# A mixture-of-experts layer on eight cores: three late experts converted to bf16 beside the expert blocks, and the shared expert's base added there

### Which function is being tuned?

```python
x = layernorm(x + attention(x))          # 16 heads, causal, rope
# feed-forward part; per core xf is 2048 x 1024, I = 4096, E = 8, K = 2
logits = relu(xf @ Wr1 + br1) @ Wr2 + br2
tg, ti = top_k(softmax(logits), 2)
tg = softmax(tg / 2)
out = silu(xf @ Ws1 + bs1) @ Ws2 + bs2   # shared expert, every token
for e in range(8):
    h = silu(xf @ We1[e] + be1[e]) @ We2[e] + be2[e]
    out = out + sum(tg * (ti == e)) * h  # two experts per token
y = layernorm(x + out)
```

### Which lines change?

Quarter 0 of expert 3's cast stays ahead of the scatter of token rows, and its other three come behind the scatter, before those of experts 4 and 5. (The casts count the shared expert as 0, so casts 1 to 5 are the experts 0 to 4.) The routed experts 5, 6 and 7 are now also cast, into a new DRAM tensor `wxl`, one quarter behind the fetches of each of the blocks 0 to 11. From block 14 on (`LATE_B`) fetches of a late expert read `wxl` and not the fp32 weights; before it they still read fp32. Block 14 first waits for all twelve quarters. The shared expert's half tiles are stored without their base; beside each of the blocks 0 to 15 one 128-row tile of `x2d` and of `acc` is loaded, added on VectorE and stored back.

```diff
--- before.py
+++ after.py
@@ -31,6 +31,7 @@
 NB = (2 * S + 8 * (BT - 1)) // BT
 
 EARLY = 5
+LATE_B = 14
 
 
 def build_nc():
@@ -61,7 +62,9 @@
     wrows = d["wr"].rearrange("e c p f -> (e c p) f")
     wsh = nc.dram_tensor("wsh", [8, 128, 8192], BF16).ap()
     wxe = nc.dram_tensor("wxe", [EARLY * 8 * 128, 8192], BF16).ap()
+    wxl = nc.dram_tensor("wxl", [(8 - EARLY) * 8 * 128, 8192], BF16).ap()
     wxev = wxe.rearrange("(e c p) f -> e c p f", c=8, p=128)
+    wxlv = wxl.rearrange("(e c p) f -> e c p f", c=8, p=128)
     x2d = nc.dram_tensor("x2d", [S, D], F32).ap()
     x2h = nc.dram_tensor("x2h", [S, D], BF16).ap()
     xs = nc.dram_tensor("xs", [NB * BT, D], BF16).ap()
@@ -80,7 +83,7 @@
     wqk_ld = [sem(f"wqk_ld{j}") for j in range(NCH)]
     wo_ld = sem("wo_ld")
     wr_ld = sem("wr_ld")
-    cast_done = [sem(f"cast_done{e}") for e in range(EARLY + 1)]
+    cast_done = [sem(f"cast_done{e}") for e in range(NE)]
 
     bq_sb = E(nc.sbuf_tensor("bq_sb", [128, 8], F32))
     bk_sb = E(nc.sbuf_tensor("bk_sb", [128, 8], F32))
@@ -130,7 +133,7 @@
     CONST_ALL = 16 * len(consts)
 
     def cast_quarter(pool, e, q):
-        dst = wsh if e == 0 else wxev[e - 1]
+        dst = wsh if e == 0 else wxev[e - 1] if e <= EARLY else wxlv[e - 1 - EARLY]
         pool.dma_start(out=dst[2 * q:2 * q + 2].rearrange("c p (f i) -> p c f i", i=1024),
                        in_=d["wr"][e][2 * q:2 * q + 2].rearrange("c p (f i) -> p c f i", i=1024)
                        ).then_inc(cast_done[e], 16)
@@ -704,6 +707,7 @@
         xg = [xT[:, i * 2048:(i + 1) * 2048] for i in range(2)]
         xbT = [xT[:, 4096 + i * 2048:4096 + (i + 1) * 2048] for i in range(2)]
         b2g = [xT[:, 8192 + i * 2048:8192 + (i + 1) * 2048].bitcast(F32) for i in range(2)]
+        mg = [xT[:, 12288 + i * 2048:12288 + (i + 1) * 2048].bitcast(F32) for i in range(2)]
         half = [misc[:, i * 512:(i + 1) * 512] for i in range(4)]
         xrow = [half[2].bitcast(BF16), half[3].bitcast(BF16)]
 
@@ -722,7 +726,9 @@
         pos_rdy = sem("pos_rdy")
         xrow_ld = [sem("xrow_ld0"), sem("xrow_ld1")]
         xrow_sc = [sem("xrow_sc0"), sem("xrow_sc1")]
-        base_ld = [sem("base_ld0"), sem("base_ld1")]
+        mg_ld = [sem("mg_ld0"), sem("mg_ld1")]
+        mg_rdy = sem("mg_rdy")
+        mg_st = sem("mg_st")
         acc_st = [sem("acc_st0"), sem("acc_st1")]
         h_mm = sem("h_mm")
         h_rdy = sem("h_rdy")
@@ -748,11 +754,6 @@
                         sp.wait_ge(xrow_sc[tt % 2], 32 * (tt // 2))
                     sp.dma_start(out=xrow[tt % 2], in_=x2h[tt * 128:(tt + 1) * 128, :]).then_inc(xrow_ld[tt % 2], 16)
 
-                def base(u):
-                    tt, dh = u // 2, u % 2
-                    sp.dma_start(out=half[u % 2], in_=x2d[tt * 128:(tt + 1) * 128, dh * 512:(dh + 1) * 512]
-                                 ).then_inc(base_ld[u % 2], 16)
-
                 def gx(b):
                     if b >= 2:
                         sp.wait_ge(xg_mm, 2 * (b - 1))
@@ -761,8 +762,6 @@
                                  ).then_inc(xg_ld[b % 2], 16)
 
                 sp.wait_ge(pos_rdy, 1)
-                base(0)
-                base(1)
                 for tt in range(NT):
                     row(tt)
                 for u in range(32):
@@ -774,12 +773,18 @@
                         sp.wait_ge(xrow_sc[0], 32 * 8)
                         sp.wait_ge(xrow_sc[1], 32 * 8)
                         gx(0)
-                    if u + 2 < 32:
-                        sp.wait_ge(acc_st[u % 2], 16 * (u // 2 + 1))
-                        base(u + 2)
+                for i in range(2):
+                    sp.wait_ge(acc_st[i], 16 * 16)
                 for b in range(NB):
                     if b + 1 < NB:
                         gx(b + 1)
+
+                    if b < NT:
+                        rows = slice(b * 128, (b + 1) * 128)
+                        if b > 0:
+                            sp.wait_ge(mg_st, 16 * b)
+                        sp.dma_start(out=mg[0], in_=x2d[rows, :]).then_inc(mg_ld[0], 16)
+                        sp.dma_start(out=mg[1], in_=acc[rows, :]).then_inc(mg_ld[1], 16)
                     for dh in range(2):
                         for t in range(2):
                             v = 4 * b + 2 * dh + t
@@ -787,17 +792,19 @@
                             sp.wait_ge(y_ev, v + 1)
                             sp.dma_start(out=hs[r0:r0 + 128, dh * 512:(dh + 1) * 512],
                                          in_=half[v % 4]).then_inc(y_st[v % 4], 16)
+                    if b < NT:
+                        sp.wait_ge(mg_rdy, b + 1)
+                        sp.dma_start(out=acc[b * 128:(b + 1) * 128, :], in_=mg[1]).then_inc(mg_st, 16)
                 for i in range(4):
                     sp.wait_ge(y_st[i], 16 * NB)
-                for i in range(2):
-                    sp.wait_ge(acc_st[i], 16 * 16)
+                sp.wait_ge(mg_st, 16 * NT)
 
             @blk.gpsimd
             def _(pool):
 
                 for c in range(8, 16):
                     pool.wait_ge(ws_ld[c], 16)
-                cast_expert(pool, 3)
+                cast_quarter(pool, 3, 0)
                 pool.wait_ge(pos_rdy, 1)
                 for tt in range(NT):
                     pool.wait_ge(xrow_ld[tt % 2], 16 * (tt // 2 + 1))
@@ -807,6 +814,8 @@
                                 ap=pos_i[:, n * 16 + tt: n * 16 + tt + 1], axis=0),
                             in_=xrow[tt % 2], in_offset=None).then_inc(xrow_sc[tt % 2], 16)
 
+                for q in range(1, 4):
+                    cast_quarter(pool, 3, q)
                 cast_expert(pool, 4)
                 cast_expert(pool, 5)
 
@@ -824,12 +833,16 @@
                     ).then_inc(b2_ld[b % 2], 16)
 
                 last_early = pool.to_reg(EARLY * 1024 - 1)
+                last_late = pool.to_reg((8 - EARLY) * 1024 - 1)
                 last_row = pool.to_reg(NE * 1024 - 1)
                 pool.wait_ge(h_mm, 96)
                 biases(0)
                 for i in range(1, EARLY + 1):
                     pool.wait_ge(cast_done[i], 64)
                 for b in range(NB):
+                    if b == LATE_B:
+                        for i in range(EARLY + 1, NE):
+                            pool.wait_ge(cast_done[i], 64)
                     for c in range(8):
                         if c < 4:
                             pool.wait_ge(h_mm, (96 if b == 0 else 128 + 32 * (b - 1)) + 8 * c + 8)
@@ -838,19 +851,23 @@
                         else:
                             pool.wait_ge(y_mm, 16 * (b - 1) + 4 * (c - 3))
 
+
                         pool.indirect_dma_start(
                             out=wpair(c), out_offset=None, in_=wxe,
                             in_offset=bass.IndirectOffsetOnAxis(ap=widx[:, b * 8 + c: b * 8 + c + 1], axis=0),
                             bounds_check=last_early, oob_is_err=False).then_inc(w_ld[c], 16)
                         pool.wait_ge(w_ld[c], 32 * b + 16)
                         pool.indirect_dma_start(
-                            out=wpair(c), out_offset=None, in_=wrows,
+                            out=wpair(c), out_offset=None, in_=wrows if b < LATE_B else wxl,
                             in_offset=bass.IndirectOffsetOnAxis(ap=widl[:, b * 8 + c: b * 8 + c + 1], axis=0),
-                            bounds_check=last_row,
+                            bounds_check=last_row if b < LATE_B else last_late,
                             oob_is_err=False).then_inc(w_ld[c], 16)
 
                     if b + 1 < NB:
                         biases(b + 1)
+
+                    if b < 4 * (NE - 1 - EARLY):
+                        cast_quarter(pool, EARLY + 1 + b // 4, b % 4)
 
             @blk.tensor
             def _(pe):
@@ -1071,8 +1088,10 @@
                                          col(EW, [1, NB]), ALU.mult, ALU.add).then_inc(rt, 1)
                 dve.wait_ge(rt, 33)
                 dve.tensor_tensor(col(EW, [1, NB]), col(EL, [1, NB]), col(EW, [1, NB]), ALU.add).then_inc(rt, 1)
-                dve.tensor_scalar_add(col(ET, [1, NB]), col(ET, [1, NB]), 65.0).then_inc(rt, 1)
-                dve.wait_ge(rt, 35)
+                dve.tensor_scalar_add(col(ET, [1, LATE_B]), col(ET, [1, LATE_B]), 65.0).then_inc(rt, 1)
+                dve.tensor_scalar_add(col(ET + LATE_B, [1, NB - LATE_B]),
+                                      col(ET + LATE_B, [1, NB - LATE_B]), float(64 - EARLY)).then_inc(rt, 1)
+                dve.wait_ge(rt, 36)
                 dve.scalar_tensor_tensor(bass.AP(widx, 0, [[NB * 8, 128], [8, NB], [1, 8]]),
                                          col(EW, [1, NB], [0, 8]), 1024.0, grid(16, [0, NB], [1, 8]),
                                          ALU.mult, ALU.add).then_inc(rt, 1)
...
@@ -1107,10 +1126,12 @@
                     dve.tensor_copy(out[:, :, t * 128:(t + 1) * 128],
                                     pT.rearrange("p (k s) -> p k s", k=8)).then_inc(xb_ev, 1)
 
```

(20 more changed lines are left out.)

### What did one profiled run look like?

How to read it: one execution, slowest core, us unless ns; L and a number is a source line. 1 busy time by engine, 2 the same in 40 slices (tenths; PEclk the granted TensorE clock), 3 DMA queues, 4 the chain that set the end, 5 groups by cost and what they waited for, 6 DMA issues and landing times. The chain is left out here.

```text
span 3266.7 us, 38103 instructions; the slowest of 8 cores (3225.7 to 3266.7 us)
## 1 busy us (share of the span) xinstructions
PE 2429.3 (74%) x14226; PEld 1388.4 (43%) x14226; DVE 607.4 (19%) x821; ACT 841.5 (26%) x1280; POOL 779.0 (24%) x740
## 2 busy tenths in 40 slices
PE   4888788666811821499977899999579969599950
PEld 2434333233300300244644567676336636366630
DVE  2465655453000000000000000000000000000017
ACT  2266666522100200022111213222112212122212
POOL 6133333153003000000012332241124112143212
PEclk8999999888965965799988999999789989799985
DMA  9999999375997999713365312515761574711138
GB/s 173 122 119 117 119 119 124 99 259 182 114 128 176 117 119 114 123 33 110 129 206 206 130 40 72 207 53 216 146 123 34 117 148 103 147 56 27 40 120 304
DMA packets 131984, 415.90 MB, mean 127 GB/s; under 512 B 54768, under 2 KB 55264, under 8 KB 115168
## 3 DMA queue, kind: packets, MB, share of 16 engines
q0 software_dynamic: 78032, 285.78, 49.6%
q1 hardware_dynamic: 53776, 127.68, 12.0%
HBM read 1476.51 MB, written 174.59 MB: 505 GB/s over the span
## 5 line engine op out<-in xcount | busy, mean ns | idle before, releaser
L934 PE MATMUL p<-ringB,h 128*128 128x512 bf16 x2944 | 685.1, 394 | 98.3 <-DMA ringB<-wr,widl 98.2
L914 PE MATMUL p<-xT,ringA 128*128 128x256 bf16 x5888 | 674.2, 279 | 82.6 <-DMA ringA<-wr,widl 82.6
L964 ACT ACTIVATE h<-p,b1g 128x256 bf16<-128x256 f32 x736 | 350.5, 476 | 1226.1 <-PE p L914 1226.1
L914 PEld LDWEIGHTS p<-xT,ringA 128*128 128x128 bf16 x5888 | 587.7, 100 | 170.9 <-issue 87.7
L899 PE MATMUL p<-ringB,h 128*128 128x512 bf16 x1024 | 244.3, 403 | 339.1 <-DVE misc L1113 339.1
L934 PEld LDWEIGHTS p<-ringB,h 128*128 128x128 bf16 x2944 | 294.5, 101 | 462.9 <-issue 154.0
L444 ACT ACTIVATE et<-pS,cst 128x1024 bf16<-128x1024 f32 (+1 forms) x320 | 325.1, 1079 | 172.0 <-PE pS L397 137.1
L899 PEld LDWEIGHTS p<-ringB,h 128*128 128x128 bf16 x1024 | 104.4, 103 | 477.2 <-issue 371.1
L953 ACT ACTIVATE h<-p,bs_sb 128x512 bf16<-128x512 f32 x128 | 88.0, 689 | 658.6 <-PE p L876 658.6
L1107 DVE COPY xT<-pT 128x1024 bf16<-128x1024 bf16 x46 | 31.8, 691 | 1097.7 <-PE pT L863 1097.7
L876 PE MATMUL p<-xT,ringA 128*128 128x512 bf16 x1024 | 225.2, 383 | 4.7 <-ACT h L953 3.4
(11 more groups left out here) (146 smaller groups left out, 1550.3 us busy)
## 6 DMA issues: line engine op xcount, KB each, us to landing
wxe<-wr POOLq DMA_DIRECT2D x20, 4096.0 KB, 167.6
hs<-misc SPq DMA_DIRECT2D x92, 256.0 KB, 2.4
wsh<-wr POOLq DMA_DIRECT2D x4, 4096.0 KB, 171.9
xs<-zeros SPq DMA_DIRECT2D x46, 256.0 KB, 84.4
xT<-xs SPq DMA_DIRECT2D x23, 512.0 KB, 4.3
xres<-x SPq DMA_DIRECT2D x16, 512.0 KB, 6.7
x2d<-x2o SPq DMA_DIRECT2D x16, 512.0 KB, 3.7
ringA<-wsh SPq DMA_DIRECT2D x8, 1024.0 KB, 8.5
```

Source lines behind the costliest of these rows:

```text
L914: mm = pe.matmul(p1[i % 3][:, 0:BT], wslot(c)[:, (oc % 4) * 1024 + k * 128:(oc % 4) * 1024 + k * 128 + 128], xbT[b % 2][:, k * BT:(k + 1) ...
L934: mm = pe.matmul(p2[v % 4][:, :], h[:, kc * BT + t * 128: kc * BT + t * 128 + 128], wslot(c)[:, k8 * 512:(k8 + 1) * 512], start=(kc == 0), ...
L964: act.activation(out=h[:, oc * BT:(oc + 1) * BT], in_=p1[i % 3][:, 0:BT], func=AF.Silu, bias=b1g[b % 2][:, oc:oc + 1]).then_inc(h_rdy, 1)
```

### What were the times without the change?

| what | value |
|---|---|
| time, median of 3 | 3266.69 us (3265.71 to 3273.76) |
| profiled execution | 3268.22 us, its slowest core's span 3266.7 us |
| spans of the cores | 3225.7 to 3266.7 us |
| TensorE matmul | busy 2429.3 us, 74% |
| DMA queue of GpSimd | 285.78 MB, 49.6% of the DMA engines' span |
| DMA queue of SyncE | 127.68 MB, 12.0% |
| `misc` sum of a half tile (L1113) | idle before it 718.4 us, of that 503.6 us until the base load `misc<-x2d` |
| shared expert's matmuls (L899) | idle before them 339.1 us, until VectorE's L1113 |
| block matmuls L914 and L934 | busy 674.2 and 685.1 us; idle before them 82.6 and 98.2 us, until a weight fetch |
| one cast, a quarter of an expert | 4096 KB written as bf16; median 167.6 us from issue to landing |

### Faster or slower?

The kernel now needs 4.5% more time.

| | before | changed kernel |
|---|---|---|
| median of its runs | 3270.23 us | 3420.76 us |
| lowest | 3265.71 us | 3410.0 us |
| profiled execution | 3268.22 us | 3411.09 us |

The changed kernel is slower: the ratio is 1.0454, with a 95% interval of 1.0393 to 1.0515. Some runs of each kernel fall in a slower state that has nothing to do with the kernel: ratios leave them out and medians don't, so compare ratios and profiled executions.

What follows compares the result with a forecast made beforehand. GpSimd's serial chain of fetches was taken to bound the block stage. 3267 - 110 (shared expert stage) + 395 (quarters) - 55 (experts 6 and 7) = about 3495 us, lowered to 3470 us, between 3320 and 3580 us.

Steps and rivals of the forecast that it cites:

- Block stage: Routed experts' blocks: GpSimd's chain of fetches sets the pace, and twelve cast quarters add 395 us, all exposed.
- 36 us a quarter: Blocks 0 to 11: a cast quarter writes 4.19 MB at about 118 GB/s, and the next block's first fetch waits.
- twelve chains: GpSimd's fetches of blocks 1 to 12: 806 us before, 769 us at least, 1201 us with twelve quarters.
- given back later: Later blocks: experts 6 and 7 come at 92 us in place of 121 us, about 55 us less.
- off the chain: Beside the blocks: the merge's extra loads and stores are small and don't lengthen GpSimd's chain; no time was added.
- the strongest case for a faster kernel: Casts slip between fetches, costing some 50 us; shared stage ends 250 us sooner; about 3010 us; faster had chance 0.11.
- Shared expert stage: Before the blocks: without base loads a half tile takes 25 us while casts run; stage ends about 110 us sooner.

### Why was the prediction right?

The forecast was 3470 us between 3320 and 3580 us, slower; measured were 3420.76 us and a ratio of 1.0454.

**Main cause.** Each of the twelve cast quarters (a quarter of an expert converted by one 4 MB transfer) stands between two blocks' weight fetches, and the fetches are a serial chain: GpSimd issues one, waits for it, issues the next. A fetch issued behind a quarter lands only when the quarter has ended. In the changed kernel such a fetch, which moves nothing, was waited for during 42.12 us, where the next took 3.25 us. The chain of blocks 1 to 12 grew from 804 to 1217 us on the slowest core, and it sets the pace. With the twelve quarters alone taken out the kernel took 3120.58 us, ratio 0.9539 to the kernel before; with eight in place of twelve it took 3288.8 us, 33 us less than the changed kernel for each one left out. The four left out were expert 5's, which no block of this data reads in bf16: a third of the cost bought nothing.

**Block stage: right in size.** The prediction's sum was 36 us a quarter, twelve chains growing from 806 to 1201 us, 55 us given back later, 340 us net. Measured on the slowest core were 804 growing to 1217 us, of which 32 us a quarter and some 30 us beside them, 86 us given back later, and 339 us net. Of the 86 us, 73 us are in the two chains that fetch the experts 6 and 7, which fell from 122 to 88 and 82 us. A quarter landed in a median of 40.2 us and cost 32 us of chain, in part because two of the blocks had a chain of 52 and 57 us without it, where TensorE and not the fetches set the pace; with it they took 78 us, like the others. That the merge of the base rows was "off the chain" was wrong in the trace: without quarters the twelve chains took 835 and 842 us with the merge and 812 and 803 us without it, on the same two cores. What that is worth in the kernel's time lies between nothing and 40 us.

**Block stage: right in the reason, which is not the only way to the wait.** The prediction said that a fetch waits since the quarter is ahead of it in the same queue. The packets show it: between 1748 and 1778 us GpSimd's queue ran 216 packets, all of the quarter's 16 KB, and the fetch issued at 1740.68 us had its 144 small ones behind them. But it doesn't follow that another queue would set the fetches free. With the same source quarters copied from ScalarE's queue, in place of the casts, the chains grew by 39 us a copy, and a fetch that moves nothing was waited for during 39.73 us. There the queues took turns: in 32 us the fetch had its 144 packets, 9 for each DMA engine, and the copy 160 packets of 32 KB. The fetch was released before the copy ended, with 79 of its queue's packets still to come. Such copies wrote twice the bytes of a cast, in larger packets, so their exact price isn't that of a cast; a cast from another queue was not tried.

The Trainium skill, page "DMA: Bandwidth & Descriptors", section "Queues, rings and completion order", says that each DMA engine takes turns between the queues that it has work for, at packet boundaries. The trace agrees, with 144 packets of one queue between 160 of the other in 32 us. The section also says that the semaphore increment is a strongly ordered write that lands only after every earlier write of that engine, across its queues; no run here shows what this adds.

**A mean of the busy share misleads.** A forecast by bandwidth (the engines are idle for half the stage before, 0.45 busy, so twelve quarters of about 36 us nearly fit) would have given some 50 us of loss. It was the strongest case for a faster kernel in the prediction. Over the twelve chains the DMA engines were busy for 0.66 of the time, so room was left. But it lay behind the quarters and not beside them: while one ran, the engines were 0.98 busy and the next fetch stood still; behind it, with only the fetches of such a block, they were 0.13 busy. Quarter and chain ran one after the other.

**Where the quarter stands in the chain doesn't matter.** With it behind a block's fourth piece the kernel's ratio was 1.0419 against 1.0454, and TensorE's wait moved from the first half of a block to the second (492 us in all, then 487 us).

**Shared expert stage: the mis-sized term.** The prediction took 110 us off its end; measured were 179 us on the slowest core and up to 216 us on another. A half tile (one tile of the shared expert's output, 256 KB) took 20 to 21 us and not 25. Its store takes turns with the casts, as the queues of core 5 show from 1257 to 1298 us, the time of two half tiles:

```profile
q0 software_dynamic: 277, 4.28, 95.1%
q1 hardware_dynamic: 279, 0.51, 3.7%
```

That is one packet of SyncE's queue (q1) for one of the casts' (q0). An estimate from these numbers: 277 packets on 16 engines in 41 us are 2.4 us a turn, and a store of some 140 packets has 9 an engine, so 21 us. Before, a store and a load came in turn and a half tile took 50 us.

The other part of the gain is the scatter of token rows, which now stands behind one quarter in place of four, and which the prediction gave no price: with the old order put back, and no late casts, the stage ended at 1440 to 1482 us in place of 1392 to 1409 us, 63 us later in the mean of the cores. Against the kernel before it still ended 130 us sooner in the mean, which is what going without the base gave. The casts ended at about the same time in all three kernels, at 1343 to 1362 us on core 3. What differs is how many of the 32 half tiles were done by then: 9 before, 18 with the old order, 26 in the changed kernel.

**What the number owes to luck.** The prediction's sum was 3495 us. The shared expert stage gave 69 us more than it took, the later blocks 31 us more, and the twelve chains cost 18 us more: 3413 us, where 3411 us were measured in the profiled execution. So the sum was 82 us too high. The forecast was nearer only by the 25 us that were taken off it on the ground that the first stage might gain more, which it did, without a working of how much.

### What carries over to other kernels?

Before you put a large transfer "behind" a chain of small ones, ask what is issued while it runs and who waits for that. In a serial chain it costs nearly its full length each time (32 of 40 us here), however much room the mean busy share of the DMA engines promises. In the same queue the small transfer stands behind the large one; from another queue it still had to wait for one large packet for each of its own. Smaller packets in the large transfer might shorten that wait; this was not tried. Read such a stage by the period of its chain and not by busy shares. Check also that someone reads what you prepare: a third of the late conversion served no fetch. Two parts of one change can have opposite signs: here going without the base and the earlier scatter, with the merge beside the blocks, made the kernel 4.6% faster by themselves, and the late conversion took back more than that.

### What did the runs show of the hardware that was not expected?

- A fetch whose indices are all out of bounds moves nothing but still has 144 packets, 9 for each DMA engine. Behind a casting transfer of its own queue they came after that transfer's last (a wait of 42.12 us). Beside a copy from another queue they went in turn with the copy's 32 KB packets (a wait of 39.73 us, behind a copy issued 0.03 us after it).
- Small stores beside a row of back-to-back casts land at a steady rate, since the two queues take turns by packets (279 to 277 in 41 us), however unlike their sizes (2 KB and 16 KB). With a store and a load in turn a half tile took 50 us, with two stores in flight 20 to 21 us.
- An out-of-bounds fetch pair isn't free even with idle engines: eight of them with the bias gathers are a chain of 38 to 40 us for a block, against about 59 us of matmuls.
